# The first graph layer's product x@W6 is taken ahead of its gather pass, beside the counting of out-degrees

## The chip, the cores and the metric

The kernel runs on one core of one Trainium2 chip. Time is the device time of one execution, in microseconds (us); a statement of a time is the median of several runs. The core's engines are TensorE (PE; PEld is its weight load), VectorE (DVE), ScalarE (ACT), GpSimd (POOL) and SyncE (SP). Each has its own queue of instructions, worked through in order; they wait for each other on semaphores. In this kernel SP issues the plain DMAs and POOL the indirect ones (gathers by a list of row numbers).

## What is computed

Four graph layers over one graph of N = 6250 nodes with 256 features and E = 106,250 edges, each with residual and layer norm. The change touches only the first layer, whose first half is

```
src, dst = edge_index
deg_out = segment_sum(edge_weight, src); deg_in = segment_sum(edge_weight, dst)
norm = edge_weight * rsqrt(deg_out[src] * deg_in[dst] + 1e-12)

def _gcn_layer(x, W, b):
    xt  = x @ W
    msg = xt[src] * norm[:, None]
    agg = segment_sum(msg, dst)          # 6250 rows of 256
    return relu(agg + b)

h6 = _gcn_layer(x, W6, b6)
h7 = _gcn_layer(h6, W7, b7)
out = h7 @ Wp + bp
```

Since the sum over edges is linear, relu(A(xW6) + b6) and relu((Ax)W6 + b6) are the same, with A the weighted adjacency.

## The kernel before

All is float32 where nothing else is said. Nodes stand in NB = 49 blocks of 128 (NBE = 50 with padding, PAIRS = 25 pairs of blocks). Edges are sorted by dst and cut into T = 888 tiles of 128; each tile belongs to one block of dst.

**Preparation (0 to about 290 us).** The edges stand in SBUF as 128 x 840. DVE and PE count out-degrees in 70 batches of 12 columns: for each, DVE writes one-hots and weighted one-hots (L1748, L1749, three of L1751) into one of two buffers, and PE adds 12 products of them into bank 7 (L834). DVE may write a buffer only when PE has finished the batch two before. The batches run in stages: 9 pairs of batches alone, 6 pairs woven with the transposes of the weights for later layers (TURN, 36 transposes L870, copied by ACT L1291), then products of these weights (L878, L881), 7 pairs, the transposes of the windows of sorted records (L826), 13 pairs. In the meantime ACT counts edges per block with a Sign and a running sum, 50 instructions for dst (at the start) and 50 for src (beside the last stage, `count_blocks(1)`, L1286). The table `x_and_degree` in DRAM has 257 columns: x is copied there by one DMA from DRAM to DRAM (L404), the out-degree into the last column when it is known (L413, L415). SP stores the transposed weights (L408, L409), and POOL clears `acc` (L661) when they have landed, since they lay in it.

**First pass (to 1417 us).** For each of the 888 tiles POOL gathers 128 rows of `x_and_degree` (L683), DVE makes one-hots of the edges' places in their block, ACT scales the rows by the edge's norm (L1342), PE multiplies the one-hot with the rows (L998), and DVE adds the bank to the tile's block in `acc` (50 x 257 columns; L2022). 40 tiles are buffered.

**Dense stage (to 1503 us).** `acc` then holds Ax. Block by block: DVE copies it to `staged_x` (L2091), PE transposes (L984), ACT copies to `turned` (L1365), PE multiplies with W6 (two L1020) and adds b6 as a product of three bfloat16 rows (L1021), ACT takes the Relu into `hq` (L1376), SP stores 128 KB to `h6_table` in DRAM (L419). Each buffer is doubled. DVE then computes sort keys (L2146 to L2150, semaphore `places`) and clears `acc` (L2153). PE starts sums in banks 4 to 7 (L1026), SP loads W7 and x (L425 to L430).

**Second pass (to 2641 us).** POOL gathers rows of `h6_table` once all stores have landed (L635, ring of 8), PE (L1037) and DVE (L1939, L1928) do as in the first pass, with a sort by src woven in (L1048, L1391, L2064 to L2068). Everything behind it waits for its sums.

Names in the change: `x_pair` is a part of `wbuf` that held nothing in this stage, `xt_turned` a part of `turned`, `b6_bc` a part of `ring`; `d_t`, `d_at`, `d_m`, `d_h` count transposed, copied, multiplied and output blocks.

Of the kernel before, what the change touches and what calls it, by code (L numbers as in the profile page):

```python
# [5 lines left out]
ALU = mybir.AluOpType  # L6
# [7 lines left out]
ds = bass.ds  # L14

P = 128
D = 256
# [82 lines left out]
def build(nc, A, out):  # L100
# [43 lines left out]
    with ctx:  # L144
# [188 lines left out]
        waited pool_waited act_waited first_staged totals_ready listed signs codes win_free acc_clear records_sorted runs_ready records_out run_rows run_cols sort_low sort_high sort_mm sort_out places table_in degrees locs_out di_z root norms scaled  # L333
# [7 lines left out]
        rows_landed rows_free row_win_in""".split()  # L341
# [9 lines left out]
        pair = {"fin_in": blocks_in} | {n: blocks_out for n in ("h_out", "tab_out")}  # L351
        BASE = {"fin_in": 0, "h_out": 0, "tab_out": 16 * PAIRS}
# [22 lines left out]
        def _(sp):  # L375
# [16 lines left out]
            bias = {"L0_gnn_b6": 0, "L2_gnn_b1": D}  # L392
            for n, o in bias.items():
                sp.dma_start(bias_rows[:, o:o + D], A[n].partition_broadcast(3)).then_inc(S["consts_in"], 16)
# [9 lines left out]
            sp.dma_start(xd_dram[0:N, 0:D], A["x"]).then_inc(S["table_in"], 16)  # L404
# [4 lines left out]
            sp.dma_start(v_dram, w_nat[0:1, 1024:1024 + 3 * D]).then_inc(S["wt_stored"], 16)  # L409

# [6 lines left out]
            def store_h6(i, q):  # L417
                sp.wait_ge(S["d_h"], i * 2 + q + 1 + 2)
                sp.dma_start(dense_rows(h6_dram, i * 2 + q), hq[:, q, :]).then_inc(pair["h_out"][q], 16)  # L419
# [4 lines left out]
            sp.wait_ge(S["d_m"], NBE + 2)  # L424
# [3 lines left out]
            sp.wait_ge(S["places"], 1)  # L428
            sp.dma_start(x_sb[:, 0:NB - 1, :], A["x"][0:(NB - 1) * P, :].rearrange("(b p) f -> p b f", p=P)).then_inc(S["x_in"], 16)
            sp.dma_start(x_sb[0:LAST, NB - 1, :], A["x"][(NB - 1) * P:N, :]).then_inc(S["x_in"], 16)  # L430
            for q in range(2):
                sp.wait_ge(pair["h_out"][q], BASE["h_out"] + 16 * PAIRS)
# [133 lines left out]
        def _(pool):  # L566
# [94 lines left out]
            pool.memset(acc_flat[:, :], 0.0).then_inc(S["acc_clear"], 1)  # L661
            pool.wait_ge(S["table_in"], 48)
# [30 lines left out]
            for q in range(2):  # L693
                pool.wait_ge(pair["h_out"][q], BASE["h_out"] + 16 * PAIRS)
# [87 lines left out]
        def _(pe):  # L782
# [59 lines left out]

            def join_runs():
# [21 lines left out]
            for m, (a, _, _) in enumerate(TURN):  # L865
                if m % 3 == 0:
                    out_degree_batch(CHUNKS[0] + m // 6, m // 3 % 2)
                if m >= 3:
                    pe.wait_ge(S["wt_copied"], m - 2)
# [1675 lines left out]
```

## Time and profile before

| | us |
|---|---|
| median of 3 runs | 6908.73 |
| lowest, highest | 6907.74, 6912.01 |
| span of the profiled execution | 6924.5 |
| first gather of the first pass | 273.6 |
| end of the first pass's last addition | 1416.9 |
| last Relu of the dense stage | 1502.9 |
| first gather of the second pass | 1506.3 |
| PE, DVE, ACT, POOL busy | 71%, 58%, 32%, 62% |

The page of the profile gives shares over the whole span, which mixes stages with different limits. For a change of one stage the table of windows (busy time of each engine, clock and DMA share in a stretch), the timeline and the counts of one line's instructions are what to read. The profiled execution is 15.8 us longer than the median of the runs without a profile. "xN" is a count of instructions; a float32 product appears as two records of PE, a float32 transpose as one. Times are of the profiled execution.

### The profile page before, as it was taken

Reading aid. Unit: us, or ns where it says so; the run is one execution under the profiler, and the core shown is the slowest. Engines: PE = TensorE matmul, PEld = TensorE weight load, DVE = VectorE, ACT = ScalarE, POOL = GpSimd, SP = SyncE. Lnnn points to the kernel's source line nnn. Section 1 sums busy time; section 2 is a strip of 40 time slices with the busy share of each in tenths; the row PEclk is TensorE's granted clock in tenths of the full one; section 3 lists DMA queues with packets and bytes.
Section 4 is the critical chain, followed back from the end, with each engine's and each line's share of the span. In section 5 each row is a group of like instructions: output and inputs, shape, how many; then the busy total and the mean of one; then the engine's idle time right before and its main releaser. Section 6 shows DMA issues by size and latency. Waiting matters only on the chain. (4 is left out here: it accounts for less than half of the span.)

```text
span 6924.5 us, 111617 instructions
## 1 busy us (share of the span) xinstructions
PE 4938.2 (71%) x21780; PEld 3389.1 (49%) x21781; DVE 4004.9 (58%) x9278; ACT 2213.2 (32%) x4089; POOL 4263.7 (62%) x4428
## 2 busy tenths in 40 slices
PE   4566656689999998998888887995555554555553
PEld 3433333357777765675555555553333333333332
DVE  8767667547777775986777776663332222332224
ACT  3433333348888872024333333541000000000000
POOL 1377777727777773004777776005777777777774
PEclk9577777799999998669999999995555555555555
DMA  3133333343333330333333335112221113212112
GB/s 100 43 106 106 106 104 104 105 115 103 103 103 104 103 104 19 120 127 118 105 105 105 105 105 123 42 32 59 66 66 53 53 52 51 52 52 53 52 53 70
DMA packets 291770, 578.41 MB, mean 84 GB/s; under 512 B 86103, under 2 KB 160163, under 8 KB 291501
## 3 DMA queue, kind: packets, MB, share of 16 engines
q0 software_dynamic: 182592, 463.57, 24.8%
q1 hardware_dynamic: 109036, 113.52, 5.3%
q14 instruction: 121, 0.98, 0.0%
q8 instruction: 21, 0.34, 0.0%
HBM read 533.27 MB, written 49.91 MB: 84 GB/s over the span
## 5 line engine op out<-in xcount | busy, mean ns | idle before, releaser
L635 POOL DMA_INDIRECT big<-h_table,stage_i x880 | 855.5, 972 | 381.9 <-PE bank L1037 191.4
L653 POOL DMA_INDIRECT big<-fwd_table,stage_i x880 | 832.5, 946 | 331.2 <-issue 269.3
L683 POOL DMA_INDIRECT big<-x_and_degree,stage_i x888 | 843.9, 950 | 274.8 <-issue 188.5
L998 PE MATMUL bank<-big,oh 128*128 128x257 f32 x1776 | 693.8, 533 | 442.7 <-DVE acc L2022 428.2
L777 POOL DMA_INDIRECT big<-bwd_table,stage_i x832 | 788.2, 947 | 260.1 <-issue 253.1
L1391 ACT ACTIVATE big<-big 128x889 f16<-128x889 f16 x840 | 873.8, 1041 | 200.7 <-PE bank L1048 160.5
L939 PE MATMUL bank<-big,oh 128*128 128x128 f32 x1760 | 455.6, 440 | 563.2 <-DMA big<-fwd_table,stage_i 562.1
L1970 DVE TENSOR_TENSOR acc<-bank,acc 128x1024 f32 x220 | 269.6, 1225 | 936.2 <-PE bank L939 498.1
L1048 PE MATMUL bank<-big 128*128 128x445 f16 (+1 forms) x3360 | 773.1, 352 | 0.0
L998 PEld LDWEIGHTS bank<-big,oh 128*128 128x128 f32 x1776 | 395.7, 252 | 740.7 <-DVE acc L2022 667.8
L970 PE MATMUL bank<-big,oh 128*128 x1760 | 450.8, 438 | 421.6 <-SPq L554 416.5
L939 PEld LDWEIGHTS bank<-big,oh 128*128 128x128 f32 x1760 | 391.8, 328 | 693.9 <-issue 693.9
L970 PEld LDWEIGHTS bank<-big,oh 128*128 128x128 f32 x1760 | 389.1, 325 | 548.9 <-issue 548.8
L1037 PE MATMUL bank<-big,oh 128*128 128x256 f32 x1760 | 567.2, 405 | 53.9 <-DVE oh L1939 50.2
L1048 PEld LDWEIGHTS bank<-big 128*128 128x128 f16 x3360 | 483.8, 144 | 160.7
L1342 ACT ACTIVATE big<-big,d_norm 128x256 f32<-128x256 f32 x888 | 366.3, 495 | 594.0 <-DVEq L2002 594.0
L1928 DVE TENSOR_TENSOR acc<-bank,acc 128x256 f32 x880 | 373.6, 425 | 248.4 <-PE bank L1037 220.4
L1178 PE MATMUL bank<-big,oht 128*128 x2640 | 403.1, 283 | 154.2 <-DVE big L2342 151.7
L2022 DVE TENSOR_TENSOR acc<-bank,acc 128x257 f32 x888 | 377.3, 425 | 205.6 <-DVE acc L2022 71.8
L1194 PE MATMUL bank<-big,oh 128*128 128x257 f32 x1760 | 456.0, 390 | 5.4 <-DVE acc L2332 4.0
L2332 DVE TENSOR_TENSOR acc<-bank,acc 128x257 f32 x880 | 372.7, 424 | 134.0 <-DVE acc L2332 94.8
L1178 PEld LDWEIGHTS bank<-big,oht 128*128 128x128 bf16 x2640 | 254.4, 96 | 347.2 <-issue 258.0
(464 smaller groups left out, 7983.3 us busy)
## 6 DMA issues: line engine op xcount, KB each, us to landing
acc<-places_in_block SPq DMA_DIRECT2D x74, 384.0 KB, 3.5
big<-x_and_degree,stage_i POOLq DMA_INDIRECT x888, 2.8
big<-h_table,stage_i POOLq DMA_INDIRECT x880
big<-fwd_table,stage_i POOLq DMA_INDIRECT x880
big<-bwd_table,stage_i POOLq DMA_INDIRECT x832
h_table<-hq SPq DMA_DIRECT2D x50, 128.0 KB, 1.7
x_table<-big SPq DMA_DIRECT2D x25, 256.0 KB, 2.2
x_turned<-turned SPq DMA_DIRECT2D x25, 256.0 KB, 2.0
```

What stands on the lines that cost most here:

```text
L635: pool.indirect_dma_start(out=gbuf[:, u % RING, 0:width], out_offset=None, in_=table, in_offset=bass.IndirectOffsetOnAxis(ap=stage_i[:, v, ...
L653: pool.indirect_dma_start(out=last_rows[:, u, :], out_offset=None, in_=table, in_offset=bass.IndirectOffsetOnAxis(ap=stage_i[:, v, u % RIN ...
L683: pool.indirect_dma_start(out=first_bufs[v][:, r, 0:D + 1], out_offset=None, in_=xd_dram, in_offset=bass.IndirectOffsetOnAxis(ap=stage_i[: ...
L777: pool.indirect_dma_start(out=packed[:, u, :], out_offset=None, in_=bwd_dram, in_offset=bass.IndirectOffsetOnAxis(ap=stage_i[:, u // RING ...
L939: mm = pe.matmul(sums[:, ds(b, 1), :].rearrange("p b f -> p (b f)"), oh[:, place, :], last_rows[:, v * RING + u, :], start=False, stop=Tru ...
L970: mm = pe.matmul(sums[:, ds(b, 1), :].rearrange("p b f -> p (b f)"), oh[:, place, :], packed[:, ds(row, 1), :].rearrange("p r f -> p (r f) ...
L998: pe.matmul(bank[u % 4][:, 0:D + 1], oh[:, r, :], first_bufs[v][:, r, 0:D + 1], start=True, stop=True).then_inc(S["mm"], 1)
L1037: pe.matmul(bank[u % 4][:, 0:D], oh[:, u % 4, :], gbuf[:, r, 0:D], start=True, stop=True).then_inc(S["mm"], 1)
L1048: mm = pe.matmul(bank[4 + 2 * k + h][:, 0:hi - lo], low_k[2 * w + k][:, :, r:r + 1].rearrange("p n a -> p (n a)"), high_k[(u + 2 * RING) % ...
L1178: mm = pe.matmul(bank[2 + u // 2][:, u % 2 * D:(u % 2 + 1) * D], oht[:, h % 2, u * P:(u + 1) * P], p3[:, s, ds(b, 1), :].rearrange("p a f ...
L1194: pe.matmul(bank[4 + u][:, 0:D + 1], oh[:, t % 12, :], msg[:, t % RING, :], start=True, stop=True).then_inc(S["l2_c"], 1)
L1391: act.activation(high_k[u % 3], iota_h, ACT.Sign, bias=high_bias[:, ds(j, 1)]).then_inc(S["sort_high"], 1)
```

## The change

- x@W6 is taken in pairs of blocks. SP loads 256 rows of x into `x_pair` (one buffer), PE transposes them (4), ACT copies them to `xt_turned`, PE multiplies (4 products of 128x256), ACT copies to `hq`, SP stores 256 rows of the product into `x_and_degree`. PE and ACT do this between the batches of out-degrees: 5 pairs in the stage of weight transposes (AHEAD), 7 and 13 in the loops behind it. The DMA of x from DRAM to DRAM goes.
- ACT's 50 counts for src are done two to a pair, between the two copies.
- `acc` is no longer cleared to 0 by POOL but filled with b6 in all rows (a copy of 50 x 256 from a broadcast row), with 0 in the last column. b6's split into three bfloat16 rows on DVE goes.
- The first pass gathers rows of x@W6. Behind it ACT takes the Relu of 5 blocks at once from `acc` into `x_sb` (9 times 128x1280, then 128x768 and 128x512), SP stores each to `h6_table` (11 DMAs), and DVE clears each part of `acc` behind it. The sort keys now come ahead of the clearing. POOL waits for the 11 stores.

```diff
+        RELU = [(n, min(n + 5, NB - 1)) for n in range(0, NB - 1, 5)] + [(NB - 1, NBE)]
+        AHEAD = 5
+        FIRST_PAIR = 15
@@ SP
-            sp.dma_start(xd_dram[0:N, 0:D], A["x"]).then_inc(S["table_in"], 16)
+            def load_x(n):
+                sp.wait_ge(S["d_t"], n * 2 + 2)
...
+                    sp.dma_start(x_pair, A["x"][ds(n * (2 * P), 2 * P), :].rearrange("(q p) f -> p q f", p=P)).then_inc(x_pair_in, 16)
+            def store_xt(n):
+                sp.wait_ge(S["d_h"], n * 2 + 4)
...
+                    sp.dma_start(xd_dram[ds(n * (2 * P), 2 * P), 0:D].rearrange("(q p) f -> p q f", p=P), hq[:, :, :]).then_inc(xt_out, 16)
+            load_x(0)
+            for n in range(AHEAD):
+                load_x(n + 1)
+                store_xt(n)
             sp.wait_ge(S["wt_copied"], WEIGHTS)
...
+            with sp.Fori(AHEAD, PAIRS - 2) as n:
+                load_x(n + 1)
+                store_xt(n)
+            load_x(PAIRS - 1)
+            store_xt(PAIRS - 2)
+            store_xt(PAIRS - 1)
             sp.wait_ge(S["degrees"], 1)
...
-            with sp.Fori(0, PAIRS) as i:
-                for q in range(2):
-                    store_h6(i, q)
+            for lo, hi in RELU:
+                sp.wait_ge(S["h6_ready"], hi)
+                rows = x_sb[:, lo:hi, :] if hi < NB else hq[:, :, :]
+                sp.dma_start(h6_dram[lo * P:hi * P, :].rearrange("(b p) f -> p b f", p=P), rows).then_inc(S["h6_out"], 16)
@@ POOL
-            pool.memset(acc_flat[:, :], 0.0).then_inc(S["acc_clear"], 1)
-            pool.wait_ge(S["table_in"], 48)
+            pool.tensor_copy(acc[:, :, 0:D], b6_bc.unsqueeze(1).to_broadcast([P, NBE, D])).then_inc(S["acc_clear"], 1)
+            pool.memset(acc[:, :, D:D + 1], 0.0).then_inc(S["acc_clear"], 1)
+            pool.wait_ge(S["acc_clear"], 2)
+            pool.wait_ge(xt_out, 16 * PAIRS)
+            pool.wait_ge(S["table_in"], 32)
@@ PE
+            def degrees_and_xt(first, last):
+                with pe.Fori(first, last) as i:
+                    out_degree_batch(i, 0)
+                    turn_x(i - (FIRST_PAIR - AHEAD))
+                    out_degree_batch(i, 1)
+                    xt_products(i - (FIRST_PAIR - AHEAD))
...
-            out_degrees(CHUNKS[0] + len(TURN) // 6, CHUNKS[1])
+            degrees_and_xt(FIRST_PAIR, CHUNKS[1])
             turn_windows(4, S["win_d_in"])
-            out_degrees(CHUNKS[1], CHUNKS[3])
+            degrees_and_xt(CHUNKS[1], CHUNKS[3])
...
-            in_turns(pe, PAIRS, d1_products, 1)
-            pe.wait_ge(S["d_h"], NBE + 2)
+            pe.wait_ge(S["places"], 1)
@@ ACT
+            def xt_and_blocks(first, last):
+                with act.Fori(first, last) as i:
+                    copy_turned(i - (FIRST_PAIR - AHEAD))
+                    count_two_blocks(i - (FIRST_PAIR - AHEAD), 1, src_kb, signs_s)
+                    copy_xt(i - (FIRST_PAIR - AHEAD))
...
-            pairs_of_outputs(0, "h_out", 6, ACT.Relu)
+            act.wait_ge(S["accd"], T + 4)
+            for lo, hi in RELU:
+                if hi * D > at[0] - 3 * J - J // 2:
+                    act.wait_ge(S["places"], 1)
+                rows = x_sb[:, lo:hi, :] if hi < NB else hq[:, :, :]
+                act.activation(rows, acc[:, lo:hi, 0:D], ACT.Relu).then_inc(S["h6_ready"], hi - lo)
@@ DVE
-            with dve.Fori(0, PAIRS) as i:
-                for q in range(2):
-                    stage_block(i * 2 + q, q, 0)
...
-            dve.wait_ge(S["d_staged"], NBE)
-            link(dve.memset(acc_flat, 0.0))
+            for lo, hi in RELU:
+                dve.wait_ge(S["h6_ready"], hi)
+                link(dve.memset(acc[:, lo:hi, :], 0.0))
```

On PE, the loop of out-degrees that follows the weight products reads before:

```order
L839 ISA
L834 MATMUL bank<-big 128x150 x12
L832 REGISTER_ALU
L834 MATMUL bank<-big 128x150 x12
L839 REGISTER_ALU
L839 COMPARE_AND_BRANCH
```

and after (L881 are the transposes of x, L890 the products with W6):

```order
L895 ISA
L864 MATMUL bank<-big 128x150 x12
L877 ISA
L878 ISA
L881 MATMUL bank<-ident,wbuf 128x128 x4
L862 REGISTER_ALU
L864 MATMUL bank<-big 128x150 x12
L886 REGISTER_ALU
L890 MATMUL bank<-wbuf,turned 128x256 x4
L895 REGISTER_ALU
L895 COMPARE_AND_BRANCH
```

Four transposes now stand between the two batches of a turn and four products behind them, so the next turn's first batch is queued behind the products.

On POOL, between the gather of the windows and the first gathers of the first pass, before:

```order
L588 DMA big<-records_by_dst,win_i_d 128x512 x7
L661 MEMSET acc 128x12850
L665 CAST stage_i<-d_idx 128x8
L683 DMA big<-x_and_degree,stage_i 128x257 x4
```

and after:

```order
L615 DMA big<-records_by_dst,win_i_d 128x512 x7
L689 COPY acc<-big 128x50x256
L690 MEMSET acc 128x50
L696 CAST stage_i<-d_idx 128x8
L714 DMA big<-x_and_degree,stage_i 128x257 x4
```

A copy that reads SBUF has taken the place of a write alone.

On SP, from the stores of the transposed weights to the loads for the layer's second half, after:

```order
L434 DMA b_times_w_ih<-acc 1x768
L436 UNCONDITIONAL_BRANCH
L436 ISA
L416 ISA
L416 DMA wbuf<-in_x 128x2x256
L420 ISA
L424 ISA
L424 DMA x_and_degree<-hq 128x2x256
...
L422 DMA x_and_degree<-hq 106x256
L445 DMA x_and_degree<-deg_out 128x48x1
L447 DMA x_and_degree<-deg_out 106x1
L452 DMA h_table<-big 128x5x256 x9
L452 DMA h_table<-big 128x3x256
L452 DMA h_table<-hq 128x2x256
```

The load of the next pair of x now stands behind the stores of the weights, the store of the degrees behind that of the last product, and 11 stores stand where 50 were.

## Rows read from the trace of the kernel before

**Rows 1.** Windows: stretch, its us, busy us of each engine, clock, DMA share, GB/s

```profile
290.00:500.00 210.00, 124.27 (x308) 72.75 (x308) 133.92 (x302) 74.22 (x205) 159.13 (x170) 0.70 0.39 105
1600.00:1800.00 200.00, 194.88 (x943) 141.30 (x942) 148.47 (x374) 165.17 (x177) 152.15 (x158) 1.00 0.36 103
```

**Rows 2.** Gathers of both passes: ns min/median/max, first and last start; one wait

```profile
L683 POOL DMA_INDIRECT big<-x_and_degree,stage_i x888: 943/949/1163, 273.6 to 1391.3; - x178
L635 POOL DMA_INDIRECT big<-h_table,stage_i x880: 943/949/1483, 1506.3 to 2628.2; - x176
  PE bank L1037: 191.4, 628
```

**Rows 3.** Timeline, end of first pass to second: start, us, engine, line, names [idle <-releaser]

```profile
1416.45 0.43 DVE L2022 TENSOR_TENSOR acc<-bank,acc 128x257 f32 x1 [0.21 <-DVE acc L2022]
...
1500.88 10.77 DVE L2153 MEMSET acc<- 128x12850 f32 x1 [2.87 <-issue]
...
1502.86 0.38 ACT L1376 ACTIVATE hq<-bank 128x256 f32<-128x256 f32 x1 [0.90 <-DMA h_table<-hq]
...
1506.28 0.94 POOL L635 DMA_INDIRECT big<-h_table,stage_i  x1 [114.00 <-issue]
...
1514.21 5.35 PE L1037 MATMUL bank<-big,oh 128*128 128x256 f32 x12 [9.98 <-DVE oh L1939]
```

**Rows 4.** Plain DMAs of SP: count, KB each, us to landing; then the stores' issue

```profile
big<-x_table SPq DMA_DIRECT2D x1, 6400.0 KB, 22.1
h_table<-hq SPq DMA_DIRECT2D x50, 128.0 KB, 1.7
...
L419 SPq DMA_DIRECT2D h_table<-hq x50: 332/337/365, 1422.5 to 1503.4; - x50
```

**Rows 5.** ACT by line, ns min/median/max: 512 and 840 elements wide

```profile
L1420 ACT ACTIVATE turned<-bank x25: 597/597/599, 2643.9 to 2759.7; 128x512 f32<-128x512 f32 x25
L1286 ACT ACTIVATE oh<-big,half_less x100: 977/981/994, 16.6 to 241.8; 128x840 bf16<-128x840 bf16 x100
```

**Rows 6.** Timeline: weight transposes at 120 and 127 us, one batch of out-degrees at 217

```profile
120.57 0.85 PE L870 MATMUL bank<-ident,acc 128*128 128x128 f32 x3
126.92 0.98 PE L834 MATMUL bank<-big 128*128 128x150 bf16 x12 [1.30 <-DVE big L1751]
127.73 0.49 PE L870 MATMUL bank<-ident,acc 128*128 128x128 f32 x3
...
217.68 0.47 DVE L1748 TENSOR_TENSOR big<-iota_b,s_loc 128x600 bf16<-128x600 bf16 x1
217.82 1.68 PE L834 MATMUL bank<-big 128*128 128x150 bf16 x12 [0.93 <-DVE big L1751]
220.29 0.47 DVE L1748 TENSOR_TENSOR big<-iota_b,s_loc 128x600 bf16<-128x600 bf16 x1
```

**Rows 7.** Timeline: four records of the product with W6, at either clock

```profile
1421.44 2.08 PE L1020 MATMUL bank<-wbuf,turned 128*128 128x256 f32 x4
1424.60 1.03 PE L1020 MATMUL bank<-wbuf,turned 128*128 128x256 f32 x4
```

**Rows 8.** Windows of 3 us in the preparation, columns as in rows 1

```profile
117.00:120.00 3.00, 2.71 (x21) 2.32 (x19) 2.88 (x6) 0.70 (x3) 2.13 (x2) 1.00 0.19 45
132.00:135.00 3.00, 1.57 (x19) 1.34 (x20) 2.88 (x7) 0.61 (x3) 0.00 (x0) 1.00 0.00 0
138.00:141.00 3.00, 2.72 (x21) 2.32 (x19) 2.88 (x6) 0.70 (x3) 0.00 (x0) 0.50 0.02 5
192.00:195.00 3.00, 2.71 (x31) 2.50 (x31) 0.67 (x2) 2.54 (x8) 0.00 (x0) 1.00 0.00 0
213.00:216.00 3.00, 2.08 (x18) 1.78 (x16) 2.83 (x6) 3.00 (x7) 0.00 (x0) 0.50 0.00 0
```

**Rows 9.** Timeline: POOL's clearing at 162 us; POOL beside DVE at 2629 us

```profile
162.47 10.81 POOL L661 MEMSET acc<- 128x12850 f32 x1 [35.55 <-DMA b_times_w_ih<-acc]
...
2629.35 2.57 DVE L2082 TENSOR_TENSOR big<-big,hq 128x512 f32<-128x512 f32 x1
2629.69 3.75 POOL L700 TENSOR_TENSOR big<-big 128x888 f32<-128x888 f32 x2
2631.84 1.68 DVE L1939 TENSOR_SCALAR oh<-iota,d_loc,d_norm 128x128 f32<-128x128 f32 x1
...
2669.68 1.66 POOL L724 CAST big<-big 128x1776 bf16<-128x1776 f32 x1
```

**Rows 10.** Timeline: weights stored at 155 us; degrees stored, first gather

```profile
157.71 1.11 SPq L409 DMA_DIRECT2D b_times_w_ih<-acc  x1
...
262.27 0.39 SPq L413 DMA_DIRECT2D x_and_degree<-deg_out  x1
```

More of the change, by code:

```diff
@@ L692, in _ @@
             first_gathers(LONG_TURNS, False, True)
-            for q in range(2):
-                pool.wait_ge(pair["h_out"][q], BASE["h_out"] + 16 * PAIRS)
+            pool.wait_ge(S["h6_out"], 16 * len(RELU))
             gathers(1, h6_dram, D, S["mm"], before_pass(1))
@@ L867, in _ @@
                     out_degree_batch(CHUNKS[0] + m // 6, m // 3 % 2)
+                if m % 6 == 1 and m // 6 < AHEAD:
+                    turn_x(m // 6)
+                if m % 6 == 4 and m // 6 < AHEAD:
+                    xt_products(m // 6)
                 if m >= 3:
@@ L1000, in _ @@
             pe.wait_ge(S["l0_ready"], 1)
+            pe.wait_ge(S["d_h"], NBE + 2)
             with pe.Fori(0, LONG_TURNS) as i:
@@ L1288, in _, with count_two_blocks, copy_turned @@
-            count_blocks(0, dst_kb, signs_d)
-            for m, (_, k, o) in enumerate(TURN):
+            def count_two_blocks(i, k, kb, to):
+                for q in range(2):
+                    b = i * 2 + q
+                    act.wait_ge(S["signs"], b + (NB + 1) * k + 1)
+                    act.activation(act_junk[q], kb, ACT.Sign, bias=half_less[:, ds(b, 1)], accum_out=to[:, ds(b, 1)]).then_inc(S["signs"], 1)
+            def copy_turned(n):
+                act.wait_ge(S["d_t"], n * 2 + 4)
+                act.wait_ge(S["d_m"], n * 2 + 2)
+                act.activation(xt_turned, bank[2][:, :], ACT.Copy).then_inc(S["d_at"], 2)
@@ new lines, in copy_xt @@
+            def copy_xt(n):
+                act.wait_ge(S["d_m"], n * 2 + 4)
+                if not (isinstance(n, int) and n == 0):
+                    act.wait_ge(xt_out, n * 16)
+                act.activation(hq[:, :, :], bank[3][:, :].rearrange("p (q f) -> p q f", q=2), ACT.Copy).then_inc(S["d_h"], 2)
+            def xt_and_blocks(first, last):
[3 more added lines that the diff above has]
+                    copy_xt(i - (FIRST_PAIR - AHEAD))
@@ new lines, in _ @@
+            act.wait_ge(S["listed"], 1)
+            act.activation(cols[:, 9:10], half_less[:, 0:1], ACT.Sign)
+            with act.Fori(0, (NB + 1) // 2) as i:
+                count_two_blocks(i, 0, dst_kb, signs_d)
+            act.wait_ge(S["listed"], 2)
+            for m, (_, k, o) in enumerate(TURN):
+                if m % 6 == 1 and m // 6 < AHEAD:
+                    copy_turned(m // 6)
+                    count_two_blocks(m // 6, 1, src_kb, signs_s)
+                if m % 6 == 4 and m // 6 < AHEAD:
+                    copy_xt(m // 6)
```

117 lines of the change are left out of this document (44 added, 73 removed).

## The prediction

> **What bounds the kernel now.** Begin with the windows, since the shares of the page mix stages. In both gather passes POOL sets the pace [rows 1, 2]: the first pass issues 888 gathers from 273.6 to 1391.3, so 1117.7 / 887 = 1.26 us each, of which 0.95 is the instruction and 0.30 the gap that always follows. In the second, (2628.2 - 1506.3) / 879 = 1.276 us each. The wait on PE there is 191.4 us in 628 pieces, 0.305 each: that is the same gap, not an extra wait. PE is busy 97% of the window at 1600 to 1800, so it is a close second, but POOL never falls back on it. What a change outside the passes is worth is therefore how much earlier POOL can issue each pass's first gather. Everything behind the second pass waits for its sums and moves with it.
>
> Two intervals matter, then. From the last addition of the first pass, ended at 1416.9, to the first gather of the second at 1506.3 are 89.4 us [rows 3]: the dense stage. And from the start to the first gather at 273.6, the preparation. In it DVE sets the pace: one batch of out-degrees follows the other after 220.29 - 217.68 = 2.61 us, and PE waits for DVE each time [rows 6].
>
> **What the change takes out.** The 89.4 us become: a Relu of 1280 columns, the store of 6400 KB in 11 pieces, and POOL's start. ACT: 512 columns take 0.60 us and 840 take 0.98 [rows 5], so 1.17 ns a column and 1.50 us for 1280; all 12,800 columns 15 us, until 1432. The first store is issued at 1416.9 + 0.1 + 1.5 + 0.1 = 1418.6. A DMA of the same 6400 KB in the same rows of 1 KB, the other way, landed after 22.1 us [rows 4]; that is slower than ACT delivers, so it ends the stage, at 1440.7. From the last landing of a 128 KB store (issued at 1503.4, 0.34 long, 1.7 to landing: 1505.4) to POOL's first gather passed 0.85 us [rows 3, 4]. The first gather comes at 1441.6, so **64.7 us earlier**. Bounds: if DMA kept up with ACT, 1432 + 0.3 + 2 + 0.9 = 1435, 71 us earlier; if writing in 11 pieces takes half as long again as the one load (33 us), 1452.5, 54 us. I take the load's value, being the same amount and row size.
>
> What is late next? DVE's clearing of 10.77 us [rows 3], now cut in 11, trails the Relus by about 1 us and ends near 1433; the sort keys (5 instructions) run while ACT takes the first two groups. PE's zero products and ACT's three Sign rows come before 1441. So nothing but the stores. PE's first product was at 1514.2, 7.9 us behind the first gather, and POOL lost nothing by it, the ring being 8 deep; now it comes some 3 us behind. I count no gain for that, since POOL sets the pace. The loads of W7 and x behind the stores keep their place relative to the gathers.
>
> **What it puts into the preparation.** One pair of blocks per two batches, so DVE needs 5.22 us a turn. ACT adds a copy of 512 (0.60), two counts (2 x 0.98) and a copy (0.60): 3.2 us, below 5.22; with six copies of weights some 4.7. ACT is no bound. PE decides, and its prices depend on the clock [rows 6, 7]. [...]
>
> The terms, on DVE's path:
> - First turns of the weight stage at the slow level: with six transposes (1.3 us) PE needs 8.5 instead of 5.2, for one turn: **3.3 us**. Four more at the fast level at 5.4: **1.0**.
> - The stores of the weights stand on SP ahead of the load of pair 6. They are issued until 158.8 [rows 10], the load lands some 5 us later, PE stands before `turn_x(6)`, and behind it the batch that frees DVE's buffer. DVE has one batch of slack: **2.5 us** (0 to 5).
> - POOL's copy of b6. The clearing at 162 was write-only and DVE kept its 2.61 us beside it. The copy reads SBUF. At 2629, DVE's addition of two SBUF operands took 2.57 us where it otherwise took 0.68, and the next 1.68 instead of 0.34, each ending with an instruction of POOL [rows 9]. The degree one-hots too have both operands in SBUF. A cast of 1776 columns took POOL 1.66 us, 0.94 ns a column, so 12,800 take 12.0, in one instruction. Bounds: 0, if DVE slips in between, and 12.5. I take the full **12.0**, as each blocked row ends with its POOL instruction. This stretch lies in the loop that DVE paces, so nothing covers it.
> - PE is idle for these 12 us and starts slow again, likewise after the turn of windows: **2.7 us** (0 to 20, if the clock swings).
> - The end. The last products (1.7), ACT's copy (0.6), the waits (0.4) and SP's issue (0.4) come between the last batch and the store of the degrees, which SP issued 0.8 us after that batch [rows 10]: 3.1 + 0.8 less 0.8, **3.0 us** (2.3 to 5).
>
> DVE's split of b6 goes (3 us), but at 280 to 283, when POOL already gathers: nothing. Together **24.5 us** (8 to 45).
>
> [...]
>
> **The sum.** The profiled span is 6924.5; 64.7 off and 24.5 on give 6884.3. The median is 15.8 us below its span, outside these stages' terms: 6908.7 - 40.2 = **6868.5, say 6869 us**.
>
> **The rivals.**
> - *POOL's copy does not hold DVE.* For: all blocked rows are of 2 to 3 us, none of 12. Against: each ended with POOL's. It gives 6869 - 12 = **6857**. Chance 0.18.
> - *The clock swings* in the loops, falling back every few turns: a fall costs about two slow turns of 3.2 us, three falls 19 us: **6888**. For: it fell at 135. Chance 0.14.
> - [...] Chance 0.03.
> - *The stores drain slower*, 33 instead of 22 us: **6880**. Against: a load of that size. Chance 0.08.
> - *The change does nothing*, because the second pass is bound by PE, not POOL, and catches up: PE at 97% speaks for it, but a start 65 us earlier moves PE as well. Near **6908** only if the preparation lost 60. Chance 0.02.
>
> The forecast itself keeps 0.55.
>
> **How the numbers follow.** Range: the first rival at 6857 and a DMA that keeps up with ACT (6 us more) give 6851; the swinging clock 6888. Held by 6850 to 6889, with less than 2 in 10 outside. A measurement of this kernel tells about 0.2%, 13.8 us, from no change, so faster means below 6895. Forecast, first, second and fourth rival lie there, less their combined mishaps: faster 0.91, same 0.05, slower 0.04.
>
> **What would show it.** In the trace after: the first gather of the first pass at 298, that of the second about 25 us behind the last addition; the store train's last landing 22 us after the first issue. A single gap of some 12 us in DVE's degree batches, beside POOL's copy. PE's 12 products of a batch at 0.98 us in most turns of the loops, and batches still 2.61 us apart there. The forecast is wrong if batches are 3.5 us or more apart (clock), if there is no gap (lock), or if POOL waits for PE in the second pass for more than its 0.30.

## The result

| | before | after |
|---|---|---|
| median, us (4 runs each) | 6910.37 | 6857.18 |
| lowest, highest | 6907.74, 6914.18 | 6856.39, 6861.44 |
| profiled execution | 6924.5 | 6854.7 |
| first gather of the first pass | 273.6 | 287.6 |
| last addition of the first pass, end | 1416.9 | 1424.0 |
| first gather of the second pass | 1506.3 | 1448.1 |
| last gather of the last pass | 6859.5 | 6790.0 |

The ratio is 0.9923, with a 95% interval of 0.9909 to 0.9937: **53 us faster**, where 40 were predicted (6869, in a range of 6850 to 6889). The time lies in the range.

The gathers of both passes in the changed kernel, which answer to [rows 2] (ns min/median/max of one, first and last start), and the page's row of the second pass:

```profile
L714 POOL DMA_INDIRECT big<-x_and_degree,stage_i x888: 942/946/1135, 287.6 to 1397.9; - x178
L662 POOL DMA_INDIRECT big<-h_table,stage_i x880: 942/946/1488, 1448.1 to 2568.8; - x176
L662 POOL DMA_INDIRECT big<-h_table,stage_i x880 | 854.3, 971 | 317.0 <-PE bank L1076 191.9
```

The second pass takes 1120.7 us against 1121.9, with the same 192 us of short waits: POOL still sets its pace, and a start 58 us earlier is kept. So the gain is again read first of all from two intervals; a third stretch is added below.

**Between the passes.** The timeline from the last addition to the first products of the second pass, which answers to [rows 3, 4] (start, us, engine, line; the idle time before and what ended it in brackets):

```profile
1423.61 0.43 DVE L2070 TENSOR_TENSOR acc<-bank,acc 128x257 f32 x1 [0.21 <-DVE acc L2070]
...
1424.13 11.28 ACT L1433 ACTIVATE big<-acc 128x1280 f32<-128x1280 f32 x10 [10.85 <-DVE acc L2070]
...
1425.43 13.68 SPq L452 DMA_DIRECT2D h_table<-big  x10
...
1439.16 1.34 SPq L452 DMA_DIRECT2D h_table<-hq  x1
...
1448.12 0.95 POOL L662 DMA_INDIRECT big<-h_table,stage_i  x1 [49.26 <-issue]
...
1455.19 3.00 PE L1076 MATMUL bank<-big,oh 128*128 128x256 f32 x6 [25.96 <-issue]
```

ACT has finished its Relus at 1435.9, SP has issued the last store at 1440.5, and POOL starts 7.6 us after that. In between, the DMA engines are full. Windows: stretch, its us, granted clock, DMA share, GB/s:

```profile
1430.00:1435.00 5.00, 0.50 1.04 338
1440.00:1445.00 5.00, 0.50 1.04 336
```

From the last addition's end to the first gather are 24.1 us, where there were 89.4. PE's first product comes 7.1 us behind the first gather (some 3 were forecast), and POOL loses nothing by it.

**The preparation.** Where DVE stood in it, beside POOL's copy of b6 (timeline, around the load of pair 6):

```profile
158.18 0.43 SPq L416 DMA_DIRECT2D wbuf<-in_x  x1
...
162.02 10.86 POOL L689 COPY acc<-big 128x12800 f32<-128x12800 f32 x1 [35.77 <-DMA b_times_w_ih<-acc]
162.74 1.11 PE L881 MATMUL bank<-ident,wbuf 128*128 128x128 f32 x4 [5.28 <-DMA wbuf<-in_x]
...
165.52 7.68 DVE L1796 TENSOR_TENSOR big<-iota_b,s_loc 128x600 bf16<-128x600 bf16 x1 [4.77 <-PE bank L864]
...
173.32 0.96 DVE L1797 TENSOR_TENSOR big<-iota_b,s_idx 128x1536 bf16<-128x1536 bf16 x1
```

Two things in a row: PE waits 5.28 us for the load that SP had issued behind the stores of the weights, and DVE 4.77 us for PE; then an instruction of 0.47 us takes 7.68 and ends at 173.2, just behind POOL's copy (172.9). Together 12.0 us. Nothing else in DVE's batches is new: they are 2.61 us apart before and behind this. A turn of PE in the loops (12 products, transposes of x, 12 products, products with W6):

```profile
218.51 0.97 PE L864 MATMUL bank<-big 128*128 128x150 bf16 x12
219.32 0.60 PE L881 MATMUL bank<-ident,wbuf 128*128 128x128 f32 x4
221.11 0.97 PE L864 MATMUL bank<-big 128*128 128x150 bf16 x12 [1.19 <-DVE big L1799]
221.93 1.93 PE L890 MATMUL bank<-wbuf,turned 128*128 128x256 f32 x8
```

PE waits 1.19 us of each turn for DVE, at a granted clock of 1.00 (208 to 243). The end of the preparation, which answers to [rows 10]:

```profile
274.05 0.60 ACT L1336 ACTIVATE hq<-bank 128x512 f32<-128x512 f32 x1 [0.72 <-PE bank L890]
...
274.99 0.37 SPq L445 DMA_DIRECT2D x_and_degree<-deg_out  x1
275.40 7.92 SPq L447 DMA_DIRECT2D x_and_degree<-deg_out  x1
...
286.60 0.19 POOL L696 CAST stage_i<-d_idx 128x8 int32<-128x8 f32 x1 [113.60 <-DMA x_and_degree<-deg_out]
```

The degrees were ready at 272.84. Their columns are issued 2.15 us later, behind the last store of the product, and 11.6 us after that POOL goes on (10.3 in the kernel before).

### The profile page after: what moved, and what is told of

Read it like the earlier page. It is cut to its first block and busy times, and to the rows that moved or that the text cites. A ratio compares the mean times of both kernels' runs of the same rounds, so it can differ in the third digit from the quotient of the medians.

```text
span 6854.7 us, 111035 instructions
## 1 busy us (share of the span) xinstructions
PE 4882.6 (71%) x21730; PEld 3365.6 (49%) x21731; DVE 3994.4 (58%) x9231; ACT 2219.2 (32%) x4049; POOL 4254.1 (62%) x4429
```

## The experiments

Each kernel is built from the changed one unless it says otherwise. Kernels of one group ran on one chip with its own runs of the kernel before; the medians of before were 6908.68, 6917.19, 6910.29 and 6909.64 us in the four groups. So kernels of different groups are compared by their ratios and by marks in their traces. Kernels with the same preparation had their first gather at 287.6, 288.5 and 291.0: a difference below 3 us in that mark says little. Much of it is the way of the degree columns, which took 9.3 to 13.6 us from issue to POOL in all these profiles. A steadier mark is DVE's stretch from its first batch behind the weight products to the end of the count: 119.3, 119.4 and 119.6 us in those three.

### Both kernels again

> The kernel before, unchanged, profiled a second time. Open question: the two profiled spans differ by 69.8 us (6924.5 and 6854.7), the two medians by 53.2. Theory A: the first profile of before was a long execution, and the 16 us lie outside the two intervals that the change touches; then this profile's span is near 6909, its first gather is again near 273.6, the first gather of the second pass near 1498 to 1506, and the surplus is found spread over the gather passes (fewer ns per gather than 1260 and 1276). Theory B: the change itself made the later stages faster by about 9 us (the distance between the profiles grows from 58 us at the second pass to 69.5 at the last); then this span is near 6924 again.

> The changed kernel, unchanged, a second profile and more timings. Both theories: 6857 within 4 us, a ratio of 0.992 to 0.993, the first gather at 287.6 within 1, that of the second pass 24 us behind the last addition.

Measured: before 6908.76 us, span 6907.0; after 6857.62 (6856.23 to 6862.85), ratio 0.9927 (0.9910 to 0.9943), span 6857.2. The two passes of before, the second time:

```profile
L683 POOL DMA_INDIRECT big<-x_and_degree,stage_i x888: 940/946/1166, 273.6 to 1390.3; - x178
L635 POOL DMA_INDIRECT big<-h_table,stage_i x880: 942/946/1482, 1505.3 to 2624.9; - x176
```

Theory A holds. In the first profile one gather's instruction took 949 ns, here 946 as in the changed kernel, and the last gather comes at 6842.4 instead of 6859.5. So the surplus of the first profile of before, 17.1 us, lies behind the first gather and is spread over the later stages (9.4 of it between the end of the second pass and the first gather from `fwd_table`). Against the second, the first profile of after differs by -52.4 us at the last gather, which agrees with the medians (-53.2), and divides as follows:

| stretch | before, 2nd profile | after | difference |
|---|---|---|---|
| start to first gather | 273.6 | 287.6 | +14.0 |
| first pass, first to last gather | 1116.7 | 1110.3 | -6.4 |
| last gather to first of second pass | 115.0 | 50.2 | -64.8 |
| second pass | 1119.6 | 1120.7 | +1.1 |
| from there to the last gather | 4217.5 | 4221.2 | +3.7 |

Two of these differences were not in the prediction, the second row and the last two together (3.4 of the 4.8 us lie between the second pass and 4645 us). The last experiment below is about the second row.

### Is it the copy that holds DVE?

```diff
-            pool.tensor_copy(acc[:, :, 0:D], b6_bc.unsqueeze(1).to_broadcast([P, NBE, D])).then_inc(S["acc_clear"], 1)
+            pool.memset(acc[:, :, 0:D], 0.0).then_inc(S["acc_clear"], 1)
```

> The changed kernel, but POOL clears the accumulator (write only) instead of copying b6 into it, so b6 is left out of the result. Theory (copy and DVE's one-hots exclude each other): DVE's wait of 7.2 us beside the copy goes; the wait of PE for the load of pair 6 (4.8 us of DVE time) stays, since it comes first; the first gather comes 7 us earlier, near 280.5, and the time is 6850. Rival (DVE was held by PE, which restarted at the slow clock, and the copy only stood beside it): the first gather stays at 287.6, the time at 6857. [...]

Measured: 6853.39 us (6848.10 to 6854.34), ratio 0.9917 (0.9901 to 0.9934), first gather at 283.1. The timeline at the same place:

```profile
161.84 10.77 POOL L689 MEMSET acc<- 128x12800 f32 x1 [35.76 <-DMA b_times_w_ih<-acc]
...
165.36 0.47 DVE L1796 TENSOR_TENSOR big<-iota_b,s_loc 128x600 bf16<-128x600 bf16 x1 [4.79 <-PE bank L864]
...
169.30 0.47 DVE L1796 TENSOR_TENSOR big<-iota_b,s_loc 128x600 bf16<-128x600 bf16 x1 [1.25 <-PE bank L864]
```

POOL is busy for the same 10.8 us at the same place, but only writes, and DVE's instruction takes its 0.47 us. So the hold of 7.2 us goes with the copy, which reads SBUF, and not with a write of the same length. Not all of it reaches the first gather in this profile: DVE gains 7.2 and loses 1.25 here and 1.2 later (a wait of 1.34 us at 250, where the changed kernel has 0.17). The 1.25 are a wait for PE, which is late after its pause of 5.30 us: at a granted clock of 0.51 (162 to 168) its 12 products of a batch took 1.71 us and the eight records of the product with W6 3.35, where they take 0.97 and 1.93 at 1.00. The hold had covered that: 7.2 - 1.25 - 1.2 = 4.8, and the first gather came 4.5 us earlier.

### The copy moved behind the degrees

```diff
+            pool.wait_ge(S["degrees"], 1)
             pool.tensor_copy(acc[:, :, 0:D], b6_bc.unsqueeze(1).to_broadcast([P, NBE, D])).then_inc(S["acc_clear"], 1)
```

> The changed kernel, but POOL waits for the degrees before it copies b6; nothing is left out. The copy (10.9 us) then lies at 273 to 284, where POOL waited until 286.6 for the stores of the degree columns anyway. Theory: the first gather comes 7 us earlier (280.5); DVE's rows behind the degrees stand for up to 10 us beside the copy, PE starts the first pass up to 10 us later, and this costs nothing since POOL runs up to 40 tiles ahead: 6850. Rival: the delay of DVE and PE at the start of the first pass reaches POOL, and its gathers pause for PE by up to 10 us at their 41st tile or later: 6857 to 6861.

Measured: 6852.17 us (6848.81 to 6852.71), ratio 0.9916 (0.9900 to 0.9933), first gather at 281.6, the first pass 1110.7 us long. On DVE and POOL behind the degrees:

```profile
267.10 11.26 DVE L1908 CAST big<-big 128x840 f16<-128x840 int32 x1
```

```profile
266.56 11.22 POOL L690 COPY acc<-big 128x12800 f32<-128x12800 f32 x1 [139.84 <-DVEq L1905]
```

The theory holds, and the cost behind the degrees is nothing: PE's first product came 23.2 us behind the first gather instead of 16.5, and POOL's pace did not change. What was not expected is which instruction stood: a cast with one input in SBUF (int32 to f16, 840 columns), 0.60 us long otherwise.

Here DVE does not lose the 2.4 us behind PE that it lost in the run without the copy: its stretch is 112.0 us long, 7.3 less than in the changed kernel, against 114.6 there. PE had paused for the same 5.30 us, but its clock rose sooner. Windows, the run without the copy first (busy us of PE, PEld, DVE, ACT, POOL, then granted clock, DMA share, GB/s):

```profile
162.00:168.00 6.00, 5.41 (x24) 4.79 (x25) 2.52 (x5) 2.55 (x5) 6.00 (x1) 0.51 0.27 84
162.00:168.00 6.00, 4.47 (x25) 4.05 (x26) 1.57 (x3) 2.54 (x5) 0.00 (x0) 0.72 0.42 132
```

The eight records of the product with W6 took 3.35 us there and 2.21 here. What a restart of PE costs DVE thus differed between two executions with the same wait, and the net 4.8 us of the run without the copy are one value of it.

### The load of pair 6 ahead of the stores of the weights

```diff
+            load_x(AHEAD + 1)
             sp.wait_ge(S["wt_copied"], WEIGHTS)
...
-            with sp.Fori(AHEAD, PAIRS - 2) as n:
+            store_xt(AHEAD)
+            with sp.Fori(AHEAD + 1, PAIRS - 2) as n:
```

> The changed kernel, but SP issues the load of pair 6 ahead of the five stores of the weights, nothing left out. It is issued near 153.3 instead of 158.2 and lands near 158, where PE needs it; PE's wait of 5.3 us (DVE's 4.8) goes. Theory: that gains only 1 us, since in the changed kernel the load's wait and the copy's hold lie over each other (4.8 + 7.2 = 12.0 of DVE); without the first the copy holds DVE for its whole 10.9 us: one wait of DVE, 10 to 11 us long, first gather near 286.5, time 6856. Rival: the two waits are independent and add, the hold stays 7.2 us, first gather near 282.8, time 6852.

Measured: 6862.18 us (6857.84 to 6863.14), ratio 0.9918 (0.9901 to 0.9934), first gather at 288.6.

```profile
162.15 11.88 DVE L1801 TENSOR_TENSOR big<-big 128x600 bf16<-128x600 bf16 x3
```

The load is issued at 153.2, and the wait of 4.8 us is gone. But now three one-hot instructions that take 1.23 us together take 11.88: the copy holds DVE for 10.65 us instead of 7.2. Both waits lay over each other, as the theory has it. DVE's stretch became 0.7 us shorter (118.6), where 1 us was expected; the first gather still missed its 286.5, since the degree columns took 13.3 us instead of 11.6. The time cannot tell theory and rival apart (0.9918 against 0.9927 is within both intervals); the length of the hold does.

### The same copy in 49 pieces

```diff
-            pool.tensor_copy(acc[:, :, 0:D], b6_bc.unsqueeze(1).to_broadcast([P, NBE, D])).then_inc(S["acc_clear"], 1)
+            for b in range(NBE - 1):
+                pool.tensor_copy(acc[:, b, 0:D], b6_bc)
+            pool.tensor_copy(acc[:, NBE - 1, 0:D], b6_bc).then_inc(S["acc_clear"], 1)
```

> The changed kernel, but the copy of b6 is written as 49 instructions of 256 columns instead of one of 12800 (and one more of 256), at the same place. Theory (exclusion holds per instruction): DVE gets in between pieces of some 0.28 us; each of its one-hot instructions waits a quarter of a microsecond at most, in the 14 us that the pieces take, 3 us lost instead of 7.2; first gather near 284. Rival: the pieces follow so closely that DVE does not get in, the wait stays at 7 us or becomes longer, first gather 287.6 or later.

Measured: 6859.52 us in a group whose before is 6917.19, first gather at 288.2.

```profile
162.39 28.93 POOL L690 COPY acc<-big 128x256 f32<-128x256 f32 x49 [35.77 <-DMA b_times_w_ih<-acc]
```

```profile
L690 POOL COPY acc<-big x49: 388/632/1135, 162.4 to 190.7; 128x256 f32<-128x256 f32 x49
```

```profile
174.17 0.96 DVE L1799 TENSOR_TENSOR big<-iota_b,s_idx 128x1536 bf16<-128x1536 bf16 x1
175.04 1.82 DVE L1801 TENSOR_TENSOR big<-big 128x600 bf16<-128x600 bf16 x3
176.79 0.66 DVE L1798 TENSOR_TENSOR big<-iota_b,s_loc 128x600 bf16<-128x600 bf16 x1
```

DVE does get in between the pieces, and four of the five instructions of a batch wait about 0.2 us (0.66 instead of 0.47; 1.82 instead of 1.23 for three); the one of 1536 columns keeps its 0.96. So here exclusion goes by the instruction. The size was wrong: POOL's pieces wait as well. They are 0.39 us long while DVE stands still, 0.63 beside a one-hot of 600 columns and 1.13 beside the one of 1536, so that the two engines take turns, piece by instruction. The pieces come 0.59 us apart on average, the copy takes 29 us instead of 10.9, and for nearly all that time DVE's batches are 3.40 us apart instead of 2.61. DVE's stretch is 118.5 us long, 0.8 less than with the single hold. Splitting spread the cost here and lowered it little.

### Three moves together

The load early, the copy late, and the degree columns ahead of the last store of the product:

```diff
-            store_xt(PAIRS - 1)
-
             sp.wait_ge(S["degrees"], 1)
...
             sp.dma_start(xd_dram[(NB - 1) * P:N, D:D + 1], deg_out[0:LAST, NB - 1:NB], allow_slow_non_contiguous=True).then_inc(S["table_in"], 16)
+            store_xt(PAIRS - 1)
```

> The changed kernel with three moves and nothing left out: the load of pair 6 ahead of the weights' stores, POOL's copy of b6 behind the degrees, and the degree columns stored ahead of the last store of the product. Theory: each wait of DVE at 160 to 173 is gone (4.8 us against the run with the copy moved alone, whose first gather came at 281.6), and the degree columns leave 2 us earlier; first gather near 275, time 6852.2 - 6.8 = 6845 to 6846. Rival: the chain of the degree columns (issue, 6272 elements of 4 bytes, landing: 12 us) is held by POOL's copy, whose end is then 11.2 us behind the degrees: 1 us lost, 276. [...]

Measured: 6848.74 us (6848.55 to 6850.59), ratio 0.9901 (0.9884 to 0.9917), first gather at 276.1. On POOL:

```profile
262.26 11.22 POOL L691 COPY acc<-big 128x12800 f32<-128x12800 f32 x1 [136.00 <-DVEq L1906]
...
274.83 0.41 POOL L698 CAST stage_i<-d_idx 128x8 int32<-128x8 f32 x1 [0.78 <-POOL acc L692]
```

POOL now waits for its own copy, no longer for the columns: the rival, and its 276. There is also a wait of DVE of 1.36 us behind PE at 170, after a product with W6 that took PE 3.58 us at 165 instead of 1.93; the granted clock was 0.80 at 162 to 168. DVE's stretch is 108.5 us, against 107.5 to 107.6 in the kernel before. The time forecast, 6845 to 6846, came from a group whose kernel before ran at 6908.68; here it ran at 6917.19.

### ScalarE takes the copy

Against the kernel of the three moves:

```diff
-            pool.wait_ge(S["degrees"], 1)
-            pool.tensor_copy(acc[:, :, 0:D], b6_bc.unsqueeze(1).to_broadcast([P, NBE, D])).then_inc(S["acc_clear"], 1)
...
-            pool.wait_ge(S["acc_clear"], 2)
...
+                    if first and u == 2 * RING:
+                        pool.wait_ge(S["acc_clear"], 2)
@@ ACT, behind its last copy of the product
+            for lo, hi in RELU:
+                o = act.activation(acc[:, lo:hi, 0:D], b6_bc.unsqueeze(1).to_broadcast([P, hi - lo, D]), ACT.Copy)
+            o.then_inc(S["acc_clear"], 1)
```

> The kernel with three moves, but ScalarE writes b6 into the accumulator (10 instructions of 1280 columns and one of 256, behind its last copy of the product), POOL clears the column alone; nothing is left out. Theory: ScalarE does not hold VectorE: the cast that took 11.13 us beside POOL's copy takes 0.60 again, PE's first product of the first pass comes some 10 us earlier relative to the first gather; POOL no longer waits for its own copy but for the degree columns (issued at 262.1, 11.7 us to landing in the changed kernel): first gather near 275 instead of 276.1, time 6847 to 6848. Rival: ScalarE's copies hold VectorE too, the cast again takes 10 us or more.

Measured: **6841.37 us** (6838.13 to 6844.75), ratio 0.9900 (0.9884 to 0.9917), first gather at 272.6. DVE, ACT and POOL:

```profile
261.18 0.60 DVE L1913 CAST big<-big 128x840 f16<-128x840 int32 x1
```

```profile
262.11 11.79 ACT L1397 ACTIVATE acc<-big 128x1280 f32<-128x1280 f32 x11
```

```profile
272.62 0.97 POOL L715 DMA_INDIRECT big<-x_and_degree,stage_i  x1 [0.86 <-POOL stage_i L695]
```

The last two edits let POOL begin its gathers ahead of the end of the copy. ScalarE writes the same columns in 11.8 us beside DVE (nine pieces of 1280 columns, one of 768, one of 512), and DVE's instructions keep their length; the cast, it is true, had ended before the copy began, but the four instructions that ran beside the copy's first pieces (L1915 to L1920: 0.60, 1.03, 0.60 and 0.96 us) have the lengths that they have in the changed kernel. The rival is out. POOL's gathers begin when the last store of the product has landed, not the degree columns, and the first comes at 272.6 instead of the 275 expected, 1.0 us earlier than in the kernel before. DVE's stretch is 107.0 us, 0.5 below the kernel before: in this profile the whole product with W6 costs the preparation nothing. By their medians this kernel is 16 us below the changed one; by the ratios, 0.9900 against 0.9927, 19 us, and the intervals of the two overlap slightly. Against the three moves (0.9901) the ratio shows no gain, though the first gather is 3.5 us earlier.

DVE's stretch, from its first batch behind the weight products to the copy of the counted degrees, in the profiles of this part; the last column is the way of the degree columns from issue to POOL, where POOL waited for them:

| kernel | DVE's stretch, us | columns, us |
|---|---|---|
| before, two profiles | 107.6, 107.5 | 10.3, 9.5 |
| changed, two profiles | 119.3, 119.4 | 11.6, 11.7 |
| without the copy | 114.6 | 11.9 |
| copy behind the degrees | 112.0 | 11.4 |
| load early | 118.6 | 13.3 |
| copy in 49 pieces | 118.5 | 12.6 |
| three moves | 108.5 | |
| copy on ScalarE | 107.0 | |

### What fills the interval between the passes

```diff
             for lo, hi in RELU:
                 sp.wait_ge(S["h6_ready"], hi)
                 rows = x_sb[:, lo:hi, :] if hi < NB else hq[:, :, :]
+                sp.dma_start(x2_dram[lo * P:hi * P, :].rearrange("(b p) f -> p b f", p=P), rows).then_inc(S["h6_out"], 16)
                 sp.dma_start(h6_dram[lo * P:hi * P, :].rearrange("(b p) f -> p b f", p=P), rows).then_inc(S["h6_out"], 16)
```

> The changed kernel, but every group of Relu rows is stored twice, the first time to a table that is not in use then; 12,800 KB instead of 6400 between the passes. Theory (the DMA engines end the dense interval, share 1.04 at 336 to 339 GB/s): from the last addition to the first gather 24.1 + 6.42 MB / 0.338 = 43 us, and the time near 6876. Rival (ACT's Relus, 1.25 us a group, or SP's issues end it): 24 to 27 us, time 6857 to 6860.

Measured: 6882.98 us (before 6917.19; the ratio, 0.9951, gives the expected 6876 on 6910). Windows as above, and the gathers of the second pass:

```profile
1450.00:1460.00 10.00, 0.50 1.04 341
```

```profile
L663 POOL DMA_INDIRECT big<-h_table,stage_i x880: 942/946/1491, 1473.0 to 2593.6; - x176
```

The last addition ended at 1429.7, so the interval is 43.3 us against the 43 of the theory and 24 to 27 of the rival. ACT's Relus took the same 11.3 us. The DMA engines end this interval at about 340 GB/s. Whether bytes or rows set that rate is not shown, since the run doubled both together. A faster Relu was not tried. The first store goes out 1.4 us behind the last addition, which bounds what it could gain.

### What a turn costs PE

The changed kernel, but PE makes the products of x with W6 twice in every turn; the result is the same. These are eight records more, about 0.22 us each by the 1.93 us that eight take in the changed kernel with the last one's tail.

```diff
-                for q in range(2):
+                for q in (0, 1, 0, 1):
                     for k in range(2):
                         mm = pe.matmul(bank[3][:, q * D:(q + 1) * D], ...
```

> [...] By the prediction's price (5.0 us a turn in the loops, 5.4 in the weight stage) the turn becomes 6.7 and 7.1 against DVE's 5.2: 20 x 1.5 + 5 x 1.9 = 39 us, first gather near 327, time 6896. By the records of the changed kernel (4.05 us from one turn's first batch to the next in the loops, 4.87 in the weight stage) it becomes 5.8 and 6.6: 20 x 0.6 + 5 x 1.4 = 19 us, of which some lies beside the copy's hold; first gather near 305, time 6874, and DVE's batches some 5.8 us apart a pair. [...]

Measured: 6876.28 us (before 6910.29), first gather at 307.0. A turn in the loops:

```profile
216.61 0.97 PE L864 MATMUL bank<-big 128*128 128x150 bf16 x12
...
218.84 3.72 PE L890 MATMUL bank<-wbuf,turned 128*128 128x256 f32 x16
222.39 0.96 PE L864 MATMUL bank<-big 128*128 128x150 bf16 x12
```

The turn is 5.78 us now, and DVE waits 0.48 us in every one. The products add 3.72 - 1.93 = 1.79, so the changed kernel's turn is 3.99, where its records gave 4.05 and the author's estimate 5.0. The first gather is at 307 instead of the 327 that the price of 5.0 gives. PE's margin was 1.2 us a turn, not 0.2. (One run.)

### Why the first pass became shorter

Seven small instructions of DVE more just ahead of the first pass, in either kernel:

```diff
@@ changed kernel
-            for o in (D,):
+            for o in (D, D):
@@ kernel before
-            for o in (0, D):
+            for o in (0, D, D):
```

> The changed kernel, but DVE splits the other bias into three bfloat16 rows twice (7 small instructions more just ahead of the first pass, as many as in the kernel before); same result. Open question: between its first and last gather the first pass took 1116.7 us in the kernel before and 1110.3 to 1111.3 in the changed one, although nothing in its loop changed; in before, POOL waits for PE at 880 to 1200 us. Theory A: the place of DVE's instructions in its program sets gaps in its loop (13.6 us of idle time without a releaser ahead of the additions at 400 to 800 us in before, 7.3 in the changed kernel); with as many instructions ahead the pass takes 1116 to 1117 again, time 6863. Theory B: it is DVE's later start against POOL; these instructions add 3 us of it, and the same follows. Theory C: neither; the pass takes 1110 to 1112, time 6857.

> The kernel before, but DVE splits the second bias twice (7 small instructions more ahead of the first pass, 3 us); same result. Theory A: the gaps in DVE's loop change with the place of its code, the first pass takes another time than 1116.7 by more than 1 us, in either direction. Theory B (a later start of DVE lets POOL reach the end of its lead earlier): it takes 1119 to 1120, time 6912. Theory C: 1116.7 again, since POOL's lead of 40 tiles is used up all the same and the pass then goes at DVE's rate.

Measured: the changed kernel 6856.48 us, first pass 289.6 to 1400.2, 1110.6 us; the kernel before 6923.03 us (6909.64 without them), first pass 274.5 to 1402.0, **1127.5 us** instead of 1116.7. DVE at the head of one turn of its loop of 40 tiles, in before (second profile), then in before with the seven:

```profile
462.79 0.17 DVE L1993 TENSOR_TENSOR z<-big 128x8 f32<-128x8 f32 x1 [3.02 <-issue]
...
465.35 1.56 DVE L2022 TENSOR_TENSOR acc<-bank,acc 128x257 f32 x3 [1.66 <-issue]
```

```profile
467.70 0.17 DVE L1993 TENSOR_TENSOR z<-big 128x8 f32<-128x8 f32 x1 [5.09 <-issue]
468.93 1.56 DVE L2022 TENSOR_TENSOR acc<-bank,acc 128x257 f32 x3 [0.32 <-issue]
```

Once in every turn DVE stands without a releaser: 3.0 + 1.7 us in before, 5.1 + 0.3 with the seven instructions ahead, 3.3 + 0.3 in the changed kernel. Its turn is then 51.3, 51.9 and 50.8 us long; POOL's 40 gathers take 50.1. DVE falls behind by the difference each turn, and when POOL's lead of 40 tiles is used up, POOL waits: from 880 us on in before. Its waits for PE between 880 and 1200 us (total, times, longest), in before and in the changed kernel, second profiles:

```profile
POOL big L683 <- PE bank L998: 30.2, 79, 1.6
POOL big L714 <- PE bank L1055: 25.0, 82, 0.3
```

The 0.3 are the gap that every gather has; 1.6 is more. Theory A holds for the kernel before (B gave 1119 to 1120). For the changed kernel it is C: the seven instructions brought its second gap to 1.8 us, but between 580.88 and 835.09 its turns are 50.8 us still, and the lead lasted. So the 6.4 us come from gaps at the loop's head, and instructions that run once ahead of the loop change these gaps. Which of the changed kernel's edits shortened them is not shown: it is not the absence of the seven instructions. What makes a gap is open too; the trace shows only that nothing is waited for. The later +4.8 us were not tried; a stretch of that kind may lie behind them.

## Why the prediction was right, point by point

- **The interval between the passes: right.** 64.7 us of gain were forecast against 64.8 in the table above (65.3 by the first profiles), the interval at 24.7 against 24.1, with the right cause. The first store went out 1.4 us behind the last addition instead of 1.7, since a Relu of 1280 columns took 1.25 us, not 1.50, and the first gather came 22.7 us behind the first store instead of 23.0. DVE's clearing ended 18.3 us behind the last addition, not 16, since each of its pieces waits 0.34 us for the one before; it still ended before the gathers.
- **The preparation: right in its cause, 10.5 us too dear** (24.5 against 14.0). By its terms:
  - first slow turns (3.3 + 1.0): nothing. No run shows the turns of 8.5 and 5.4 us of which these terms are made, nor a turn of 5.0 in the loops; they were the author's estimate. A turn of the weight stage took PE 4.87 us and one of the loops 4.05, both below DVE's 5.22. The slow and the fast level are two lengths of the same work: 12 products of a batch take 1.68 or 0.98 us, four records of the product with W6 2.08 or 1.03 [rows 6, 7]. In the changed kernel the batches of the first turn took 1.66 us at 113.3 and 1.26 at 116.3, and 0.96 from 119.4 on; in before they took 1.68 at 119.1, 1.55 at 121.7 and 0.97 from 124.3 on. (The granted clock is no help here: it reads 1.00 from 112 us on in both kernels, over the long batches too [rows 8].) By the rows a turn of the loops at the fast level would be 2 x 0.81 + 4 x 0.107 + 8 x 0.217 = 3.8 us, the tails of the last records taken off [rows 6, 7]; the 1.2 us more in the estimate of 5.0 come from no row, and 4.05 was measured. In the second profile of the changed kernel DVE did wait for PE, 0.59 us at 121 and 0.43 at 132: 1.0 us.
  - the load of pair 6: 4.8 us of DVE's time instead of 2.5, near the upper bound of 5. Its place and cause were right.
  - the copy of b6: 7.2 instead of 12.0. The copy took 10.9 us, as the price of a column was 0.85 ns instead of 0.94, and its first 3.5 us fell into the wait above. The prediction added the two as if they came one after the other; the run with the load early shows 10.65 us for the copy alone.
  - restarts after pauses (2.7, which no row or run shows): some 0.3 (0.17 at 255, and 3.85 instead of 3.7 behind the turn of the windows). Without the copy 2.4 us appear in one profile and none in the other, the one with the copy behind the degrees.
  - the end: 2.6 instead of 3.0 (its own terms add up to 3.1). This is near by luck: the columns left 2.15 us behind the degrees, where it was 0.1, PE's last batch took 0.98 us instead of 1.68, and the columns' way 1.3 us longer. The last two were not in the sum.
- Not forecast: DVE's batch behind the weight products came 1.1 us earlier than in before. 4.8 + 7.2 + 0.3 + 2.6 - 1.1 = 13.8.
- **The conversion to the median: failed.** It took the 15.8 us between span and median for a constant of the kernel. It was one of that execution: the second profile of before has 6907.0 beside a median of 6908.68. The sum itself was made of two intervals in which 0.3% are a few tenths of a microsecond, so the -40.2 hold against either profile.
- **What was not in the sum:** the first pass, -6.4, and the later stages, +4.8. The prediction read from [rows 1, 2] that POOL sets the pace of both passes throughout. In the kernel before this fails in the first pass from 880 us on, where POOL waits for PE and PE for DVE, which is why that pass had 6.4 us to lose. With +14.0 for +24.5 the sum is -40.2 - 10.5 - 6.4 + 4.8 = -52.3, against -53.2 by the medians.
- **The rivals.** That the copy does not hold DVE named almost the measured time, 6857, and was false: the hold is there, and the 12 us came off elsewhere. The time alone would have confirmed it. The clock did not swing in the loops, and no run shows what a fall in them costs; the 3.2 us of a slow turn were the author's estimate. The granted clock was 1.00 at 112 to 150, 180 to 200 and 208 to 243, and 0.92 at 250 to 270. It was low behind PE's two pauses in this profile, 0.50 at 162 to 168 and 0.67 at 175 to 180. The stores did not drain more slowly (22.7 us from the first one to the first gather, at 336 to 338 GB/s).
- **What holds DVE.** POOL's copy, which reads SBUF, held it for 7.2 us, and for 10.65 of its 10.9 us where DVE met it from its start; POOL's clearing of 10.77 us, which only writes, did not (0.47 us for the instruction that took 7.68). ScalarE kept its own pace: 1.25 us for a Relu of 1280 columns, 1.26 for a piece of the copy beside DVE. What the last version rests on, that DVE does not wait for ScalarE, is shown by the four instructions of that run.

## What to carry to other kernels

Two stalls of one engine that lie over each other are not added, and taking away the first of them may show next to nothing; look for the pair. Where a mark such as a first gather hangs on a transfer of varying length, compare the busy engine's own stretch ahead of it. Before a long GpSimd instruction that reads SBUF is placed, see what VectorE does beside it (here it was held 7.2 to 10.7 us by one of 10.9 to 11.2), and give the work to ScalarE (11.8 us, VectorE's instructions kept their lengths) or to a place where VectorE has slack rather than cut it in pieces (49 pieces saved 0.8 us). A span and a median are only set off against each other with a second profile.

## What had not been expected of the hardware

- A VectorE cast with a single SBUF input (int32 to f16, 840 columns) was held 10.7 us by GpSimd's copy: 11.26 us instead of 0.60.
- GpSimd's copies of 256 columns came 0.59 us apart on average beside VectorE's one-hots, where the long copy's rate gives 0.22; a piece was 0.39 us long with VectorE standing still, 0.63 and 1.13 beside it.
- A store of a column of 6250 elements of 4 bytes (two DMAs) kept the DMA engines full at 3 GB/s (share 1.04 at 274 to 278 in the run without the copy) and needed 9.3 to 13.6 us from issue to the engine that waits.
- PE's restart behind the same pause of 5.30 us: granted clock 0.51 over the next 6 us in one execution, 0.72 in another.
- Seven instructions more ahead of a loop, 3 us of work, made the kernel before 13 us slower (one run of each; the first pass alone 10.8 us longer).
